# Eight-core transformer kernel: maxima of causal attention carried in a row of the queries, loads at the start reordered, routing matmuls reordered

**Profiler page.** One profiled execution on the slowest core, in us unless ns is written; L12 is line 12 of the kernel. 1 busy time (PEld: TensorE's weight loads), 2 busy tenths in 40 slices (PEclk: granted clock), 3 DMA queues, 4 the chain that ended last, 5 costly groups with the idle time before them and its releaser, 6 DMA issues.

```text
span 204.5 us, 4120 instructions; the slowest of 8 cores (199.5 to 204.5 us)
## 1 busy us (share of the span) xinstructions
PE 192.9 (94%) x1593; PEld 162.6 (79%) x1593; DVE 111.0 (54%) x399; ACT 89.1 (44%) x193; POOL 35.0 (17%) x78
## 2 busy tenths in 40 slices
PE   6797999899999999999899999999989999999993
PEld 4597998778768768788699998889867578779982
DVE  1598876563652652652766556792047942579100
ACT  2443321856576575565423214324347164432420
POOL 5285532020120120220400002041020000204100
PEclk9998888999999999999999888999999999999999
DMA  6999999600000000000000000000000000000001
GB/s 127 273 282 357 326 362 328 218 2 0 3 0 0 2 3 0 0 3 0 0 0 5 0 0 3 0 0 3 0 0 5 0 5 3 0 0 3 0 0 29
DMA packets 3158, 11.98 MB, mean 59 GB/s; under 512 B 449, under 2 KB 961, under 8 KB 2881
## 3 DMA queue, kind: packets, MB, share of 16 engines
q1 hardware_dynamic: 2992, 11.67, 18.0%
q10 hardware_dynamic: 146, 0.04, 0.1%
HBM read 11.58 MB, written 0.13 MB: 57 GB/s over the span
## 4 chain that ended last, share of the span: by engine, by line
PE 81%; DVE 8%; DMA 3%; ACT 3%; issue 2%; SPq 0%; DVEq 0%
PE ps L379 8%; PE ps L333 8%; PE ps L574 7%; PE ps L490 4%; PE ps L586 4%; PE ps L368 4%; PE ps L370 4%; PE ps L369 4%; PE ps L502 3%; DMA w<-w_in 3%; PE ps L655 2%; PE ps L603 2%; PE ps L436 2%; PE ps L423 2%; PE ps L319 2%; PE ps L439 2%
## 5 line engine op out<-in xcount | busy, mean ns | idle before, releaser
L1308 POOL TENSOR_TENSOR rstd<-mv,mhalf 128x1 f32<-128x1 f32 x28 | 15.0, 551 | 125.2 <-DVE mv L968 125.2
L333 PE MATMUL ps<-ident_b 128*128 128x256 bf16 x225 | 31.3, 279 | 0.0
L333 PEld LDWEIGHTS ps<-ident_b 128*128 128x128 bf16 x225 | 21.9, 102 | 5.7 <-issue 2.8
L810 ACT ACTIVATE wide<-ps 128x512 f32<-128x512 f32 x18 | 10.7, 597 | 28.2 <-PE ps L370 27.4
L379 PE MATMUL ps<-w,wide 128*128 128x128 f32 x144 | 21.1, 299 | 1.1 <-DVE wide L1017 1.1
L368 PE MATMUL ps<-z_high,w_high 128*128 128x256 f32 x64 | 20.4, 318 | 0.6 <-DVE w_low L1069 0.6
L379 PEld LDWEIGHTS ps<-w,wide 128*128 128x128 f32 x144 | 19.7, 212 | 1.3 <-DVE wide L1017 1.3
L370 PE MATMUL ps<-z_high,w_low 128*128 128x256 f32 x64 | 18.9, 296 | 0.0
L369 PE MATMUL ps<-z_low,w_high 128*128 128x256 f32 x64 | 18.9, 296 | 0.0
L1017 DVE TENSOR_TENSOR wide<-wide,ps 128x512 f32<-128x512 f32 x18 | 12.3, 685 | 11.3 <-ACT wide L810 9.3
L784 ACT COPY xT<-ps 128x128 f32<-128x128 f32 x26 | 6.8, 266 | 22.4 <-PE ps L319 18.8
(11 more groups left out here) (200 smaller groups left out, 381.8 us busy)
## 6 DMA issues: line engine op xcount, KB each, us to landing
w<-w_in SPq DMA_DIRECT2D x2, 2048.0 KB, 26.4
w<-w_in SPq DMA_DIRECT2D x9, 384.0 KB, 9.1
wb<-wb_in SPq DMA_DIRECT2D x4, 768.0 KB, 15.2
wa<-wa_in SPq DMA_DIRECT2D x1, 256.0 KB, 17.0
rope<-rope_in SPq DMA_DIRECT2D x1, 256.0 KB, 18.5
x<-x_in SPq DMA_DIRECT2D x1, 128.0 KB, 3.8
x_out<-x SPq DMA_DIRECT2D x1, 128.0 KB, 2.6
cols<-cols_in ACTq DMA_DIRECT2D x1, 32.5 KB
```

What stands on the lines that cost most here:

```text
L333: pe.matmul(ps[:, bank, 0:SPARE_WIDTH].rearrange("p (n c) -> p n c", c=P), ident_b[:], ident_b[:, None, :].broadcast_to([P, SPARE_WIDTH // ...
L810: act.activation(gate[:, e % 2, :], ps[:, UPG[e % 2], :], ACT.Silu).then_inc(silu_done, 1)
L1308: pool.tensor_tensor(rstd[:, t:t + 1], mv[:, t, 1:2], mhalf[:, t:t + 1], ALU.pow).then_inc(root_ready, 1)
```

**Old kernel.**

- Median of 3 executions: 205.13 us (203.92 to 205.77)
- The profiled execution: 206.25 us, span of its slowest core 204.5 us
- Spans of the 8 cores: 199.5 to 204.5 us
- Mean granted TensorE clock: 0.967 on cores 0 to 3, 0.981 to 0.992 on cores 4 to 7
- Busy share of the span: TensorE 94%, VectorE 54%, ScalarE 44%, GpSimd 17%
- Chain of waits: TensorE 81%, VectorE 8%, DMA 3%, ScalarE 3%

**Computes.**

```python
x = L0_attn_x                                   # (8, 256, 128) float32
x = x + 0.5 * L0_ffn(ln(x))                     # 8 experts, top 2, and a shared one; SiLU gates
x = x + L0_attn(ln(x))                          # 4 blocks of linear attention with GELU MLPs
x = x + 0.5 * L0_ffn(ln(x))
x = x + 0.5 * L1_ffn(ln(x))                     # experts choose 64 tokens each
x = x + L1_attn(ln(x))                          # causal attention, 16 heads of 8
x = x + 0.5 * L1_ffn(ln(x))

# L1_attn
q, k, v = split(x @ W_attn + b_attn); q, k = rope(q), rope(k)
att = softmax(where(causal, q @ k.T / sqrt(8), -inf))
y = (att @ v) @ W_proj + b_proj

# L1_ffn
probs = softmax(x @ gate_w.T)
g, m = top_k(probs.T, 64)                       # for each of 8 experts
h = gelu(x[m] @ w1) @ w2
out[m] += g * h
```

**Change tried.** It has three parts. At the start the column parameters are loaded second on SyncE's queue, the first two experts' weights are loaded in two pieces each (the down weights last), and the row parameters are issued by ScalarE behind its first cast. In the routed feed-forward the last spread of the probabilities goes ahead of the first gather, two spare matmuls are gone, and the second gather stands between the first expert's matmuls. In the causal attention the keys get a one in row 24 of each group of 32; the negated maxima are written into a padded array `mpad`, whose transpose by four (or two) matmuls, with the queries added by a matmul with the identity, gives queries with the maximum in row 24; ScalarE copies them to `stq`, and the turned scores are taken from `stq`. Only two banks of the second half still use `lower`. `mpad` lies in `wide` and `stq` in `w_high`.

```diff
--- before.py
+++ after.py
...
@@ -104,7 +106,7 @@
 
 SPARE = {"start": 8, "ffn0_norm": 7, "ffn0b_norm": 26, "ffn0_columns": 4, "attn0_norm": 5, "attn0_exp": 10,
          "attn0_inverse": 4, "attn0_norm1_0": 11, "attn0_norm1_1": 10, "attn0_norm1_2": 10, "attn0_norm1_3": 14, "attn0_norm2": 4, "ffn1_norm": 4, "ffn1_rows": 2, "ffn1_columns": 1, "ffn1_softmax": 14, "ffn1_rank": 3,
-         "ffn1_gather": 2, "attn0_scaled1": 4, "attn0_scaled2": 4, "attn1_norm": 10, "attn1_columns": 4}
+         "attn0_scaled1": 4, "attn0_scaled2": 4, "attn1_norm": 10, "attn1_columns": 4}
 SPARE_WIDTH = 2 * P
@@ -145,6 +147,7 @@
         ident = sb("ident", [P, P])
         ident_b = sb("ident_b", [P, P], BF16)
         nident = sb("nident", [P, P])
+        ident_r = sb("ident_r", [P, P], F32R)
         warm = sb("warm", [P, SPARE_WIDTH], BF16)
         ones = sb("ones", [1, SEQ])
         tie = sb("tie", [P, HT, SEQ])
@@ -218,7 +221,9 @@
         high = sb("high", [P, HIGHS, SEQ], F32R)
         stk = sb("stk", [P, 2, HG, SEQ], F32R)
         vaug = sb("vaug", [P, HT, HEADS, ROWS])
-        mneg = sb("mneg", [P, HT, 4, HG], BF16)
+        mpad = wide[:, 0, :].bitcast(BF16).rearrange("p (t h c) -> p t h c", t=HT, h=HG)
+        mneg = mpad.rearrange("p t h (g r) -> p t g h r", r=ROWS)[:, :, :, :, MAX_ROW]
+        stq = w_high[:, 0:2, :].rearrange("p e c -> p (e c)").rearrange("p (h t) -> p h t", h=HG)
 
         ex = w0[:, 0:3 * 4 * BANK // W0, :].rearrange("p e c -> p (e c)").rearrange("p (n g t) -> p n g t", n=3, g=4)
         ot = hid[:].rearrange("p f t -> p (f t)").rearrange("p (h c) -> p h c", h=HT)
...
@@ -299,7 +305,11 @@
         @block.sync
         def _(sp):
             sp.dma_start(x[:], a["x"].rearrange("(h p) d -> p h d", p=P)).then_inc(x_loaded, 16)
-            for e in range(EXPERTS0):
+            sp.dma_start(cols[:], a["cols"]).then_inc(cols_loaded, 16)
+            for part, loaded in ((slice(0, 2 * H0), w0_loaded), (slice(2 * H0, W0), down_loaded)):
+                for e in range(2):
+                    sp.dma_start(w0[:, e, part], a["w0"][e][:, part]).then_inc(loaded[e], 16)
+            for e in range(2, EXPERTS0):
                 sp.dma_start(w0[:, e, :], a["w0"][e]).then_inc(w0_loaded[e], 16)
             for b in range(NBLK):
                 sp.dma_start(wb[:, b, :], a["wb"][b]).then_inc(wb_loaded[b], 16)
@@ -371,6 +381,8 @@
                         ins.then_inc(done, 1)
 
                 def down(e):
+                    if call == 0 and e < 2:
+                        pe.wait_ge(down_loaded[e], 16)
                     pe.wait_ge(prod_done, E + e + 1)
                     if e >= 2:
                         pe.wait_ge(added, HT * (call * (EXPERTS0 - 1) + e - 1))
@@ -389,7 +401,7 @@
                 normal(n)
                 up(0)
                 if call == 0:
-                    pe.wait_ge(par_loaded, 32)
+                    pe.wait_ge(cols_loaded, 16)
                 for t in HALVES:
                     ins = pe.matmul(ps[:, LG0, P + t * EXP:P + (t + 1) * EXP], z[:, half(t)], cols[:, COL_RW:COL_RW + EXP], start=True, stop=True)
                 ins.then_inc(lg_ready, 1)
@@ -562,18 +574,29 @@
                         ins = pe.matmul(ps[:, XF[k], 0:CAP], xs[:, t, :], onehot[:, t, k, :], start=(t == 0), stop=(t == HT - 1))
                     ins.then_inc(xin_ready, 1)
 
+                def up_tiles(c, k, tiles):
+                    for f in tiles:
+                        ins = pe.matmul(ps[:, UP[c % 2], (k * F1T + f) * CAP:(k * F1T + f + 1) * CAP],
+                                        w1[:, 2 * c + k, f * P:(f + 1) * P], xin[:, c, k * CAP:(k + 1) * CAP], start=True, stop=True)
+                    return ins
+
+                def up_first():
+
+                    if call == 0:
+                        pe.wait_ge(w1_loaded, 16)
+                    pe.wait_ge(xin_done, G + 1)
+                    up_tiles(0, 0, range(2))
+                    gather_one(1)
+                    up_tiles(0, 0, range(2, F1T))
+                    pe.wait_ge(xin_done, G + 2)
+                    up_tiles(0, 1, range(F1T)).then_inc(h_ready, 1)
+
                 def up(c):
                     if c >= 2:
                         pe.wait_ge(h_done, C + c - 1)
-                    if call == 0 and c == 0:
-                        pe.wait_ge(w1_loaded, 16)
-                    for k in range(2):
-                        if k == 0 or c == 0:
-                            pe.wait_ge(xin_done, G + k + 1 if c == 0 else G + c + 2)
-                        for f in range(F1T):
-                            ins = pe.matmul(ps[:, UP[c % 2], (k * F1T + f) * CAP:(k * F1T + f + 1) * CAP],
-                                            w1[:, 2 * c + k, f * P:(f + 1) * P], xin[:, c, k * CAP:(k + 1) * CAP], start=True, stop=True)
-                    ins.then_inc(h_ready, 1)
+                    pe.wait_ge(xin_done, G + c + 2)
+                    up_tiles(c, 0, range(F1T))
+                    up_tiles(c, 1, range(F1T)).then_inc(h_ready, 1)
 
                 def down(c):
                     pe.wait_ge(h_done, C + c + 1)
@@ -608,13 +631,13 @@
                 spread_one(1)
                 spread(1)
                 spread(2)
+                spread(3)
+                gather_one(0)
                 spare(DOWN, "ffn1_rank")
-                gather_one(0)
-                spread(3)
-                spare(DOWN, "ffn1_gather")
-                gather_one(1)
+                up_first()
                 for c in range(PAIRS):
-                    up(c)
+                    if c >= 1:
+                        up(c)
                     if c + 1 < PAIRS:
                         gather(c + 1)
                     gates_turned(c)
@@ -656,6 +679,13 @@
                                             start=(fresh and k == 0), stop=True, skip_group_check=True)
                     return ins
 
+                def with_maximum(t, hgs, bank):
+
+                    for k, hg in enumerate(hgs):
+                        pe.matmul(ps[:, bank, half(k)], mpad[:, t, hg, :], ident_b[:], start=(k == 0), stop=False, skip_group_check=True)
+                    o = ps[:, bank, 0:len(hgs) * P].rearrange("p (h t) -> p h t", t=P)
+                    pe.matmul(o, ident_r[:], q[:, hgs[0]:hgs[-1] + 1, half(t)], start=False, stop=True, skip_group_check=True).then_inc(row_ready, 1)
+
                 def lower(t, bank, groups):
 
                     for hg in range(HG):
@@ -689,7 +719,7 @@
                     pe.matmul(ps[:, A1_PROJ[t], 0:P], yoT[:, half(t)], wa[:, 3 * P:], start=False, stop=True,
                               skip_group_check=True).then_inc(proj_ready, 1)
 
-                q, k = stk[:, 0], stk[:, 1]
+                q, k, ql = stk[:, 0], stk[:, 1], stq
                 LOW, HIGH, ALL = (0, 1), (2, 3), (0, 1, 2, 3)
                 every = range(HG)
@@ -711,31 +741,36 @@
                 pe.wait_ge(max_done, 1)
                 masked((0, 1), cmaskT, P, HG, 0)
                 pe.wait_ge(max_done, 2)
-                masked((2, 3), cmaskT, P, HG, 0)
-                products(0, ALL, k, q, 0, 0, P, every)
-                lower(0, 0, LOW)
+                with_maximum(0, every, 3)
+                masked((2,), cmaskT, P, HG, 0)
                 pe.wait_ge(max_done, 3)
                 masked((4, 5), cmask, SEQ, 2, P)
                 products(4, LOW, q, k, P, 0, SEQ, (2, 3)).then_inc(s_ready, 1)
-                lower(0, 0, HIGH)
+                pe.wait_ge(row_done, 1)
+                products(0, LOW, k, ql, 0, 0, P, every).then_inc(t_ready, 1)
+                masked((3,), cmaskT, P, HG, 0)
+                products(0, HIGH, k, ql, 0, 0, P, every).then_inc(t_ready, 1)
                 pe.wait_ge(max_done, 4)
                 masked((6, 7), cmask, SEQ, 2, P)
                 products(4, HIGH, q, k, P, 0, SEQ, (2, 3)).then_inc(s_ready, 1)
 
+                pe.wait_ge(p_done, 1)
+                with_maximum(1, (0, 1), 0)
                 pe.wait_ge(max_done, 5)
                 products(4, LOW, k, q, 0, P, P, every, fresh=True)
                 lower(1, 4, LOW)
+                pe.wait_ge(max_done, 6)
+                with_maximum(1, (2, 3), 1)
+                pe.wait_ge(row_done, 2)
+                products(4, HIGH, k, ql, 0, P, P, (0, 1), fresh=True)
                 pe.wait_ge(p_done, 2)
-                masked((2, 3), cmaskT, P, HG, 0)
-                pe.wait_ge(max_done, 6)
-                products(4, HIGH, k, q, 0, P, P, every, fresh=True)
-                lower(1, 4, HIGH)
-                products(0, HIGH, k, q, P, P, P, every)
-                lower(1, 0, HIGH)
-
+                masked((2,), cmaskT, P, HG, 0)
+                pe.wait_ge(row_done, 3)
+                products(4, HIGH, k, ql, 0, P, P, (2, 3), first=2).then_inc(t_ready, 1)
+                masked((3,), cmaskT, P, HG, 0)
+                products(0, HIGH, k, ql, P, P, P, every).then_inc(t_ready, 1)
                 masked((0, 1), cmaskT, P, HG, 0)
```

(37 more changed lines are left out.)

**Predicted.** The prediction took a load to bound the start, TensorE's order the attention and routing, with the attention's path then changing engine. 205.1 us less 1.8 (attention), 0.5 (start) and 0.3 (routing) gave 202.5 us, range 200.9 to 204.6.

**After the run.** The edit cost 1.2% of the run time.

| | kernel before | changed kernel |
|---|---|---|
| Median of 5 executions (before: the three above and two more) | 204.4 us (203.88 to 205.77) | 207.61 us (206.88 to 209.07) |
| Ratio, 95% interval | | 1.0121 (1.0073 to 1.017) |
| Span of the slowest core, profiled execution | 204.5 us | 205.9 us |
| Spans of the other seven | 199.5 to 203.8 us | 198.6 to 202.4 us |

The changed kernel is 1.2% slower. The experiments further down ran on two chips where in most executions, whatever the kernel, several cores are held at a granted clock of 0.81 from about 12 to 172 us; such cores are left out there, and spans of single cores are compared instead of totals.

The account below looks back on a forecast made before the run.

Parts of the forecast that it names:

- The prediction's sum: Whole kernel: 205.1 us less 1.8 for attention, 0.5 for start and 0.3 for routing gives 202.5 us.
- The strongest way to end slower: Attention: ScalarE's copies delay exponentials, handovers cost more, TensorE's clock falls in new gaps; about 206 us, slower by over 1% 0.05.
- The attention: Causal attention: exponentials follow the last maxima back to back, most outputs run between them; end near 171.4 instead of 173.2 us.
- The path: Attention: the limiting chain leaves TensorE for VectorE's last two maxima, then four ScalarE exponentials of 1.02 to 1.08 us.
- Adding the maxima: Attention: five groups of eight small matmuls adding negated maxima go, 0.55 us each, together 2.75 us.
- Turning the maxima: Attention: eleven other small matmuls are added, about 0.9 us, with three ScalarE copies.
- The last maximum: Attention, VectorE: last two maxima start at once, without 0.24 us idle, and end near 165.8 instead of 166.09 us.
- The third exponential: Attention, ScalarE: begins near 166.6 instead of 166.19 us, after the last maxima are turned and copied.
- the outputs: Attention, TensorE: one block of 2.8 us would mostly run between exponentials, only the last quarter left behind the last one.
- The start: First weight cast, waiting 6.89 us for a load: 256 KB less to move ahead of it, one more issue; 0.5 us saved.
- The routing: Routed feed-forward: spare matmuls of 0.22 us go, expert matmuls fill the second gather's wait; 0.15 us per call, 0.3 us.

**Why the prediction was wrong.**

**Main cause.** The new attention lets TensorE's granted clock fall from 1.00 (2.4 GHz) to 0.50 (1.2 GHz) for 10 to 13 us on some cores. On the slowest core of the changed kernel that makes the stage 30.66 us long; on cores that keep the clock it is 26.09 us, and it was 26.31 us before. The prediction's sum took the full clock in this stage as given, and this is the step that failed. In the five executions of the changed kernel 12 of 40 cores have a mean clock of 0.949 to 0.961 and spans of 203.6 to 207.4 us, at least one in each execution and always the slowest, while the 28 others average 199.8 us. The time is that of the slowest core, so the whole run pays. The fall itself is seen in the traces, on one core of the changed kernel and on two of the kernel with the new attention alone; for cores that were not traced the low mean and the longer span together are the sign, as a stretch at 0.81 elsewhere lowers the mean too (cores 0 to 3 of the kernel before, at 0.966 and 0.967).

That it is the attention was shown by kernels with parts of the change, on two chips, counting the cores that were not held at 0.81 there. With the new attention alone 10 of 24 had the low mean, with the old attention and the new loads and routing none of 32, in the kernel before none of 62. With the whole change and eight matmuls of 128 partitions more, which add zeros in the attention, none of 32 had it either (with sixteen, none of 12), and the two executions with no core held at 0.81 took 202.0 and 201.5 us. Half of these 32 ran on a chip on which the new attention did not run without the zeros.

**The strongest way to end slower** was said to be copies and handovers that cost more, and the fall of the clock in new gaps for want of spare matmuls, with about 206 us and a chance of 0.05 for all of slower. The fall of the clock and nearly the time were right, the chance was far too low. The gaps are not borne out: TensorE was busy for all of the 2 us ahead of the fall, and from the stage's first matmul to the place of the fall, some 13 us, it stood idle for 0.35 us on cores that fell and on cores that did not, 0.26 us before the change and 0.25 us with the zeros. The attention lost no spare matmuls either. What had changed more is what TensorE did. Five groups of eight 128-partition matmuls were gone, and short products of 32 partitions, turned maxima and masks stood closer together. The zeros add work on all partitions and shorten the pause as well, so no run separates the two. The Trainium skill (TensorE: Matmul & The Clock Gate, Part 1) sees a clock that is set by how busy TensorE has recently been and speaks of idle gaps as what throttles it again; here the busy time in the profile was full, so the busy share of a trace did not foretell the clock, and the measurement decides. That the same program falls on one core and not on the next fits with what the same part says of a monitor that runs free of the kernel; no run here shows that monitor.

**The attention, predicted to save 1.8 us, saved 0.22 us at full clock.** This is the term that failed even without the clock. The path was to change from TensorE to ScalarE's exponentials once the last maxima were done. But TensorE stays the limit up to the last output, 7.8 us of it without a break before the outputs. From the first masks for the turned scores to the outputs its work takes 9.43 us where it took 9.66 us. Adding the maxima shrank from 2.94 to 0.46 us, which is 2.48 us instead of the 2.75 us of the sum. Four prices took nearly all of it back. Turning the maxima takes 1.30 us, where 0.9 us was predicted. A block of 16 score products over four groups of 32 partitions had taken 0.60 us; split into two blocks of eight over two groups each, every block takes 0.59 us, so the split costs as much again. In all the products, with the waits behind them, take 0.34 us more. Masks of one bank take 0.32 us each where two banks together took 0.43 us before, and with a wait of 0.21 us for the third maximum the masks take 0.61 us more. The extra for products and masks was left out of the sum.

The wait also moved. The last maximum was to start at once; it waits 0.73 us for its products on TensorE (0.24 us before) and ends 13.20 us behind the stage's first matmul, where 12.71 us was measured before and 12.4 us predicted. The third exponential stands behind the copy of these maxima and starts 1.24 us later than before against the stage's first matmul (0.4 us was predicted). The exponentials then run back to back, as predicted, but the outputs, which were to be spread between them, stand behind the last scores in TensorE's order and start only 0.22 us earlier, as one block of 2.8 us. The Trainium skill (TensorE: Matmul & The Clock Gate, Part 3) has matmuls of 32 rows run side by side when each is in another row group; the 0.60 us for sixteen products over four groups and the 0.59 us for eight over two agree.

**The start, predicted to save 0.5 us, saved more.** The cast behind the second load comes 0.6 us earlier on average, as said. What was not seen is that on most cores it lets VectorE's chain of tiny operations meet one of GpSimd's subtractions instead of two, each worth about 1.1 us. With the old loads 3 of 16 traced cores have their third product by 15.2 us, with the new ones 42 of 48; on one core it is 17.01 us before and 14.78 us after. The slowest core of the profiled execution is not among the 42: 16.84 us. Start and routing together are worth 2.1 and 1.4 us by the means of cores not held at 0.81 on two chips, where 0.8 us was predicted. **The routing**, predicted at 0.15 us for each call, measured 0.11 us in the first and 0.15 us in the second.

**The sum**, therefore, was right in sign for every part at full clock. An estimate for the changed kernel at full clock is 202 to 203 us: the 204.4 us of the kernel before, less 1.4 to 2.1 us for start and routing and 0.2 us for the attention. The clock of a few cores turned it into 207.6 us.

**What to carry to other kernels.**

Where matmuls are taken out of a stage that runs at the full clock, look at the granted clock of every core afterwards, in several executions: on the slowest-core metric a fall on one core in eight is paid in full, and a mean over cores hides it. A few full-height matmuls that add zeros to an open bank are a cheap test of that. As a remedy they must be set against what the change saves: here the stage takes 26.74 us with them and took 26.31 us with the old attention, so the better choice is to keep the old attention and take the new start and routing alone. Count small-partition matmuls by how many groups run side by side and not by their number: in this case half the groups at a time was twice the time.

**What was not expected of the hardware.**

- The clock fell to 0.50 while TensorE was busy for 2.00 of 2.00 us, on 1 of 8 traced cores of the changed kernel and 2 of the 4 cores not held at 0.81 in the trace of the kernel with its attention alone, and it stayed there for 10 to 13 us.
- With eight matmuls of 128 partitions by 256 columns more, spread over the stage, it stayed at 1.00 on all ten traced cores not held at 0.81, although they only add zeros.
- Operations on 4 to 16 elements per partition, alone or in pairs, took 1.32 to 1.41 us on VectorE where they met a 1.3 us subtraction of GpSimd, and about 0.26 us otherwise.
